# Attention weights computed with sources on the partitions in a four-block graph network

## The edit

For the four heads and the five wide attentions, the exponential's tile now has sources on its partitions and all 512 destinations along it. The transposes "trans" and the copies "place" of these attentions go. Two more broadcast rows are made by TensorE: the destination scores ("brow") and the shift of the softmax ("mrow"). The extremum per destination is still taken in the old orientation, its tile written as bf16 and not read; the four tiles of "max" come before one "shift". VectorE gets two steps on 128x512 tiles: "sub" takes the shift from the lifted scores ahead of the exponential, "cut" takes the minimum with the mask (0 or 2^100) behind it. All four tiles of "cut" precede the first product "gather". In the three layers the turns of a tile follow the last norm. The orders of all engines and the banks (MERGES) are new. The last attention (DOTS) keeps its old steps.

```diff
-BIG = 1e30
+BIG = 2.0 ** 100
...
+    def weighed(m):
+        do("lift", m, 0)
+        do("lift", m, 1)
+        for i in tiles:
+            do("sub", m, i)
+            do("soft", m, i)
+            if i + 2 < TILES:
+                do("lift", m, i + 2)
+            if i:
+                do("cut", m, i - 1)
+        do("cut", m, TILES - 1)
     def attention(m, after):
-        if m < DOTS:
-            do("rows", m)
+        do("rows", m)
+        do("brow", m)
+        for t in tiles:
+            do("max", m, t)
+        do("shift", m)
+        do("mrow", m)
+        weighed(m)
+        for t in tiles:
+            do("gather", m, t)
+            after(t)
...
-            for i in ((), (), (0,), (1, 2, 3))[t]:
+            for i in ((), (0,), (1,), (2, 3))[t]:
                 do("norm", k, i)
-                do("turn", turn, i)
+            if t == TILES - 1:
+                for i in tiles:
+                    do("turn", turn, i)
...
-    every = HEADS * TILES
...
-    for i in range(every):
-        h, t = divmod(i, TILES)
-        if i + 2 < every:
-            do("max", *divmod(i + 2, TILES))
-        if i + 1 < every:
-            do("shift", *divmod(i + 1, TILES))
-            do("lift", *divmod(i + 1, TILES))
-        do("soft", h, t)
-        do("trans", h, t)
-        if i:
-            do("place", *divmod(i - 1, TILES))
-            do("gather", *divmod(i - 1, TILES))
-        if first and (h, t) == (0, 2):
-            do("fold2")
-        if t == 1 and h + 1 < HEADS:
+    for h in range(HEADS):
+        weighed(h)
+        if h:
+            do("elu_exp", h - 1)
+            do("elu", h - 1)
+        if h + 1 < HEADS:
             do("rows", h + 1)
-        if t == 1 and h:
-            do("elu_exp", h - 1)
-        if t == 3 and h:
-            do("elu", h - 1)
-    do("place", HEADS - 1, TILES - 1)
-    do("gather", HEADS - 1, TILES - 1)
+        for t in tiles:
+            do("gather", h, t)
+            if first and (h, t) == (0, 0):
+                do("fold2")
+            if h + 1 < HEADS:
+                do("max", h + 1, t)
+                if t == 2:
+                    do("brow", h + 1)
+        if h + 1 < HEADS:
+            do("shift", h + 1)
+            do("mrow", h + 1)
...
+        def max_junk(u, m, t):
+            if m < HEADS:
+                return HX[u][:, :, HF:2 * HF].bitcast(BF16)[:, :, (t % 2) * HF:(t % 2 + 1) * HF]
+            place = V1[u][:, 2 * N + (t % 2) * (N // 2):2 * N + (t % 2 + 1) * (N // 2)]
+            return place.bitcast(BF16).rearrange("p (s d) -> p s d", d=P)
...
-                    m, t = n
-                    act.wait_ge(*by("DVE", "max", u, n, g))
-                    z = Z[u][:, t, :]
-                    act.activation(z, z, ACT.Prelu, bias=b_cols(u, m)[:, t:t + 1], scale=-1.0,
+                    m, i = n
+                    read = of = "brow", u, (m,), g
+                    if m == 0 and i >= 2:
+                        read = "values1", u, (T - 1,), g
+                    elif 0 < m <= HEADS:
+                        read = "gather", u, (m - 1, T - 1), g
+                    act.wait_ge(s_pe, max(product(*of)[1], product(*read)[1]))
+                    act.activation(Z[u][:, i, :], bank(*of)[:, :], ACT.Prelu, bias=a_cols(u, m)[:, i:i + 1],
                                    alpha=SLOPE).then_inc(s_act, 1)
                 elif name == "soft":
                     m, t = n
+                    z = Z[u][:, t, :]
                     if m < DOTS:
-                        act.wait_ge(*by("ACT", "lift", u, n, g))
-                    act.wait_ge(*by("DVE", "shift", u, n, g))
-                    z = Z[u][:, t, :]
-                    act.activation(z, z, ACT.Exp, bias=cols[u][:, m % 2, 2, t:t + 1],
-                                   scale=1.0 if m < DOTS else -1.0).then_inc(s_act, 1)
+                        act.wait_ge(*by("DVE", "sub", u, n, g))
+                        act.activation(z, z, ACT.Exp).then_inc(s_act, 1)
+                    else:
+                        act.wait_ge(*by("DVE", "shift", u, n, g))
+                        act.activation(z, z, ACT.Exp, bias=cols[u][:, m % 2, 2, t:t + 1],
+                                       scale=-1.0).then_inc(s_act, 1)
                 elif name == "place":
-                    m, t = n
                     act.wait_ge(*product("trans", u, n, g))
-                    act.activation(Z[u][:, t, :], bank("trans", u, n, g)[:, :], ACT.Copy).then_inc(s_act, 1)
+                    act.activation(Z[u][:, n[0], :], bank("trans", u, n, g)[:, :], ACT.Copy).then_inc(s_act, 1)
...
-                elif name == "rows":
+                elif name in ("rows", "brow"):
                     m = n[0]
                     if m < HEADS:
                         b = begin(by("DVE", "cols1", u, (), g))
@@ -868,23 +903,32 @@
                         b = begin(by("ACT", "values2", u, (T - 1,), g))
                     else:
                         b = begin(by("DVE", "score", u, (m - ATT_L1, T - 1), g))
-                    transposes(b, [a_cols(u, m)[:, t:t + 1].broadcast_to([P, P]) for t in range(T)])
+                    col = a_cols(u, m) if name == "rows" else b_cols(u, m)
+                    transposes(b, [col[:, t:t + 1].broadcast_to([P, P]) for t in range(T)])
+                elif name == "mrow":
+                    m = n[0]
+                    b = begin(by("DVE", "shift", u, n, g))
+                    transposes(b, [cols[u][:, m % 2, 2, t:t + 1].broadcast_to([P, P]) for t in range(T)])
...
-                    needs = [by("ACT", "place", u, n, g)]
+                    if m == DOTS:
+                        needs = [by("ACT", "place", u, (t,), g)]
+                        weights = [weightsT(u, t)[:, s, :] for s in range(T)]
+                    else:
+                        needs = [by("DVE", "cut", u, (m, T - 1), g)]
+                        weights = [Z[u][:, s, t * P:(t + 1) * P] for s in range(T)]
                     if m == 0 and t == 0:
-                        needs.append(by("POOL", "mask", u, (), g, "ones1"))
+                        needs += [by("POOL", "mask", u, (), g, "ones1"), by("ACT", "values1", u, (T - 1,), g)]
...
-                    c, z = cols[u][:, m % 2], Z[u][:, t, :]
-                    mask = (MT if m <= HEADS else MN)[u][:, t, :]
-                    of = ("rows", u, (m,), g) if m < DOTS else ("dots", u, (t,), g)
+                    c = cols[u][:, m % 2]
+                    if m == DOTS:
+                        if t == 0:
+                            dve.wait_ge(*by("POOL", "unmask", u, (), g))
+                        dve.wait_ge(*product("dots", u, (t,), g))
+                        dve.tensor_tensor_reduce(Z[u][:, t, :], bank("dots", u, (t,), g)[:, :], MN[u][:, t, :], -1.0,
+                                                 3e38, ALU.add, ALU.min, c[:, 0, t:t + 1]).then_inc(s_dve, 1)
+                        continue
                     if m == 0:
                         dve.wait_ge(*by("ACT", "maskT", u, (t // 2,), g))
-                    elif m == DOTS and t == 0:
-                        dve.wait_ge(*by("POOL", "unmask", u, (), g))
-
-                    read = of
-                    if m == 0 and t >= 2:
-                        read = "values1", u, (T - 1,), g
-                    elif 0 < m <= HEADS:
-                        read = "gather", u, (m - 1, t), g
-                    dve.wait_ge(s_pe, max(product(*of)[1], product(*read)[1]))
-                    dve.tensor_tensor_reduce(z, bank(*of)[:, :], mask, -1.0, 3e38, ALU.add, ALU.min,
-                                             c[:, 0, t:t + 1]).then_inc(s_dve, 1)
+                    if t >= 2:
+                        dve.wait_ge(*by("DVE", "max", u, (m, t - 2), g))
+                    dve.wait_ge(*product("rows", u, (m,), g))
+                    dve.tensor_tensor_reduce(max_junk(u, m, t), by_tile(bank("rows", u, (m,), g)[:, :]),
+                                             by_tile((MT if m <= HEADS else MN)[u][:, t, :]), 1.0, -3e38, ALU.add,
+                                             ALU.max, c[:, 0, t:t + 1]).then_inc(s_dve, 1)
                 elif name == "shift":
-                    m, t = n
+                    m = n[0]
+                    if m < DOTS:
+                        most, low, shift = (cols[u][:, m % 2, i, :] for i in range(3))
+                        dve.wait_ge(*by("DVE", "max", u, (m, T - 1), g))
+                        dve.tensor_tensor(low, most, b_cols(u, m), ALU.add).then_inc(s_dve, 1)
+                        dve.wait_ge(*by("DVE", name, u, n, g, "low"))
+                        dve.scalar_tensor_tensor(out=shift, in0=low, scalar=SLOPE, in1=low, op0=ALU.mult,
+                                                 op1=ALU.max).then_inc(s_dve, 1)
+                        continue
+                    t = n[1]
                     least, low, shift = (cols[u][:, m % 2, i, t:t + 1] for i in range(3))
                     dve.wait_ge(*by("DVE", "max", u, n, g))
```

(164 more changed lines are left out.)

164 lines of the change are left out of this document (47 added, 117 removed).

## What the kernel has to compute

```python
def attention_scores(s_src, s_dst, mask):           # blocks 0, 1 and 2
    e = leaky_relu(s_src[:, :, None] + s_dst[:, None, :], 0.2)
    return softmax(where(mask, e, -big), axis=sources)

h = relu(layernorm(x))
x = x + block0(h)   # 4 heads of width 128, elu, then one attention of width 256
h = relu(layernorm(x))
x = x + block1(h)   # 3 layers: attention, layernorm, feed-forward 256-1024-256, layernorm
h = relu(layernorm(x))
x = x + block2(h)   # one attention
h = relu(layernorm(x))
x = x + block3(h)   # attention whose scores are full products (h A) h^T
```

## Baseline

| what | value |
|---|---|
| median of three runs | 3389.7 us |
| profiled execution, its own time | 3390.56 us |
| its span in the trace | 3388.8 us |
| instructions | 47907 |
| ScalarE (ACT) busy | 2357.5 us (70%) |
| VectorE (DVE) busy | 1855.8 us (55%) |
| GpSimd (POOL) busy | 1346.5 us (40%) |
| mean TensorE clock granted | 0.992 of full |
| TensorE's share of the chain that ended last | 67% |

### Its profile

The page is one execution under the profiler, slowest core; times in us unless marked ns, Lnnn a source line. Parts: engine busy times, 40 slices in busy tenths (PEclk is TensorE's granted clock), DMA queues, the critical chain, the costliest instruction groups (busy, mean ns, idle before and its releaser), DMA issues.

```text
span 3388.8 us, 47907 instructions
## 1 busy us (share of the span) xinstructions
PE 3254.1 (96%) x15776; PEld 2424.8 (72%) x15776; DVE 1855.8 (55%) x6914; ACT 2357.5 (70%) x3955; POOL 1346.5 (40%) x3576
## 2 busy tenths in 40 slices
PE   7899999999999999999999999999999999999998
PEld 5776767767776777677777676877767776876765
DVE  5654535566654555665654447665545555654445
ACT  6687556868776676878685665887767876885454
POOL 3124543451434433342435544033544453233552
PEclk9899999999999999999999999999999999999999
DMA  5000000000000000000000001000000000000000
GB/s 193 1 1 1 1 12 21 7 32 26 1 1 19 13 7 19 26 13 7 26 1 1 1 20 49 14 13 1 1 19 14 1 22 29 14 7 1 7 7 19
DMA packets 42633, 56.56 MB, mean 17 GB/s; under 512 B 2577, under 2 KB 32145, under 8 KB 42385
## 3 DMA queue, kind: packets, MB, share of 16 engines
q1 hardware_dynamic: 42384, 53.51, 5.0%
HBM read 45.11 MB, written 8.39 MB: 16 GB/s over the span
## 4 chain that ended last, share of the span: by engine, by line
PE 67%; ACT 14%; DVE 9%; POOL 7%; issue 3%; DMA 0%; SPq 0%; DVEq 0%; ACTq 0%
PE ring L834 56%; PE ring L829 9%; ACT Z L779 2%; ACT Z L771 2%; ACT L779 2%; DVE Z L1049 2%; POOL norm_c L680 2%; ACT L796 2%; ACT Z L784 2%; DVE Z L1030 1%; DVE stats L1008 1%; ACT G L742 1%; ACT V L796 1%; POOL norm_c L682 1%; POOL norm_c L678 1%
## 5 line engine op out<-in xcount | busy, mean ns | idle before, releaser
L834 PE MATMUL ring<-HX,Z 128*128 128x257 f32 x3072 | 735.3, 383 | 9.5 <-ACT Z L784 8.1
L677 POOL TENSOR_TENSOR norm_c<-mv,c_eps 128x1 f32<-128x1 f32 x640 | 138.5, 216 | 1517.3 <-DVE mv L1010 1108.9
L834 PE MATMUL ring<-Z,FW 128*128 128x512 f32 x1536 | 699.0, 593 | 3.1 <-ACT V L796 1.6
L834 PEld LDWEIGHTS ring<-HX,Z 128*128 128x128 f32 x3072 | 561.5, 190 | 108.6 <-ACT Z L784 24.5
L779 ACT ACTIVATE Z<-Z,cols 128x512 f32<-128x512 f32 x640 | 457.2, 718 | 114.2 <-DVE cols L1063 45.4
L771 ACT ACTIVATE Z<-Z,ab 128x512 f32<-128x512 f32 x576 | 410.6, 716 | 92.2 <-DVE cols L1049 91.7
L834 PEld LDWEIGHTS ring<-Z,FW 128*128 128x128 f32 x1536 | 277.0, 190 | 264.5 <-issue 250.9
L742 ACT ACTIVATE G<-G,norm_c 128x256 f32<-128x256 f32 x384 | 229.7, 599 | 289.1 <-POOL norm_c L682 288.7
L829 PE MATMUL ring<-ident,Z 128*128 128x128 f32 x2560 | 383.9, 276 | 48.4 <-ACT Z L779 38.2
L829 PEld LDWEIGHTS ring<-ident,Z 128*128 128x128 f32 x2560 | 304.9, 142 | 167.3 <-ACT Z L779 83.8
L1078 DVE RECIPROCAL rden<-ring 128x1 f32<-128x1 f32 x640 | 105.1, 164 | 565.5 <-PE ring L834 563.5
(11 more groups left out here) (107 smaller groups left out, 5205.0 us busy)
## 6 DMA issues: line engine op xcount, KB each, us to landing
V<-in_adj SPq DMA_DIRECT2D x16, 1024.0 KB, 5.4
X<-in_x SPq DMA_DIRECT2D x16, 512.0 KB, 4.9
out<-G SPq DMA_DIRECT2D x16, 512.0 KB, 3.2
FW<-in_L_gnn_W SPq DMA_DIRECT2D x6, 1024.0 KB, 8.8
V<-in_L_gnn_W SPq DMA_DIRECT2D x16, 256.0 KB, 2.9
V<-in_L_gnn_attn SPq DMA_DIRECT2D x16, 256.0 KB, 3.2
W<-in_L_gnn_W SPq DMA_DIRECT2D x2, 512.0 KB, 7.2
s_row<-in_L_gnn_attn_w SPq DMA_DIRECT2D x6, 128.0 KB, 8.1
```

What stands on the lines that cost most here:

```text
L677: pool.tensor_tensor(c[:, 0, t:t + 1], mv[u][:, t, 1:2], c_eps[:, :], ALU.add).then_inc(s_pool, 1)
L834: ins = pe.matmul(b, left, right, start=(k == 0), stop=(k == len(lhs) - 1))
```

## On the chip

Run time stayed within half a per cent, up by 0.2%.

The changed kernel takes 3400.6 us (median of 20 runs, 3395.6 to 3404.1) against 3392.3 us (20 runs) of the kernel before: a ratio of 1.002, interval 1.0014 to 1.0026. It is slower by 8 us; 3280 us were forecast, between 3215 and 3365 us.

What follows compares the result with a forecast made beforehand. The prediction took TensorE to bound the kernel. From 3390 us it took 150 us of TensorE work and added 40 us of TensorE idle time: 3280 us, between 3215 and 3365 us, with a chance of 0.85 for faster.

Steps and rivals of the forecast that it cites:

- TensorE bounds the kernel, so less work on it shortens it: Whole kernel: TensorE is busy for 3254.1 of 3388.8 us, so what the change does to its work decides first.
- A net saving of 150 us on TensorE: In 144 attentions, 576 groups of transposes go (282 us) and 288 groups for the new rows come (132 us).
- ScalarE's saving: ScalarE loses 576 copies of 587 ns, 338 us, falling to about 2020 us; none of it counts by itself.
- VectorE at 2520 us: VectorE's 1856 us gain 822 for subtraction and minimum per tile, lose 156 of small column steps; still below TensorE.
- The other two units fill TensorE while one is in its chain: During a unit's attention the others mostly keep TensorE busy; its idle time grows from 135 to about 175 us.
- The sum: Whole kernel's time: 3390 us, less 150 of TensorE work, plus 40 of added idle time, gives 3280 us.
- The way to a slower kernel: VectorE's delays idle TensorE 1.4 us more in each of 144 attentions, 202 us: 3442 us; chance of slower 0.12.

## Looking back

### Why the prediction was wrong

The main cause: the change moved work from TensorE, which bounds the kernel, into a chain of VectorE steps, and what TensorE then loses to waiting and to its lower clock is a little more than it saves. TensorE's work, counted at full clock, fell by about 140 us; its idle time rose by 86 us (134.7 to 221.0) and its loss at the lower of its two clocks by about 67 us (23.9 to 91.2). The sum is the 13.5 us by which the profiled span grew (the medians of the times differ by 8 us). The added waiting is for VectorE: it ends 131.2 us of TensorE's waits where it ended 24.1 us before, ScalarE 81.0 us where it ended 101.2 us. With VectorE's two new steps (the subtraction of the softmax's shift and the minimum with the mask) cut to a quarter of their columns the changed kernel took 3324.6 us instead of 3400.6; with these two cut to 16 columns of 512 and the maxima to a quarter, 3293.1 us.

- *TensorE bounds the kernel, so less work on it shortens it.* Right in direction, not one for one. Leaving out half of the transposes of the kernel before, with half of the columns of their copies, took about 111 us of work off TensorE and 74 us off the time.
- *A net saving of 150 us on TensorE.* About right: some 140 us at full clock, an estimate that is loose by 10 to 30 us. TensorE's busy time fell by only 73 us, because some 67 us more of it went to the lower clock; busy time is not work.
- *ScalarE's saving counts for nothing by itself.* Not tested alone. ScalarE lost 390 us of work, and TensorE's waits for it fell by 20 us.
- *VectorE at 2520 us, 77% of the span, below TensorE.* The size was nearly right (2413 us, 71%), and so were the two new steps (680 and 705 ns). What was drawn from it was not: being below TensorE on average does not mean room. Past the first 400 us there are four windows of 200 us in which TensorE is busy for only 170 to 186 us, with a clock of 0.92 to 0.96, and in all four VectorE is busy for over 75% (154 to 162 us).
- *The other two units fill TensorE while one is in its chain, so that its idle time grows only to about 175 us.* This is the step that failed. It grew to 221 us. In the longest wait, 9.1 us, all three units were in an attention at once, and their steps stood behind each other on VectorE; there was no unit left to fill TensorE. The last minimum of an attention, which precedes its first product, accounts for 29 waits and 63.9 us. In the kernel before, the longest wait for an exponential was 1.7 us (the longest of all, for a normalised tile from ScalarE, 7.9 us).
- *The sum has no term for the clock.* This failed too. After the long wait eight products took 3.79 us, at a granted clock of 0.50, that took 1.90 us at the full clock; over the kernel the lower clock cost some 67 us more than before, nearly as much as the added idle time.
- *The way to a slower kernel: VectorE delays each attention, 202 us of idle time.* The right mechanism with too small a chance. Its size was not right: idle time grew by 86 us. Only with the clock, which it did not count, does the cost come to 154 us.

Of these 154 us, 100 went away when VectorE's steps were made as light as could be (1665 us busy, less than the 1855.8 us of the kernel before); about 53 us remained. Whether they belong to the chain without overlap or to the new orders was not separated, and stays open. The kernel before, with its old orders, half of its transposes gone and 448 us of steps that nothing waits for put on VectorE, took 3512.9 us, 112 us more than the changed kernel; that gives no sign against the new orders, but its load stands at other places, so it does not clear them.

The Trainium skill, "TensorE: Matmul & The Clock Gate", section "HAM oscillation — how this bites in real kernels", tells of a kernel whose TensorE falls back to half rate at every wait for a transfer. Here the granted clock was 0.50 in 38 stretches instead of 10, and the waits that the trace shows for TensorE are for VectorE and ScalarE; they are 141 in number, so not each of them led to such a stretch.

### What to carry to other kernels

When work is moved off the engine that bounds a kernel, look where the receiving engine is dense, not at its mean: an in-order engine that several units share fills up in bursts. Beside the idle time of TensorE, leave a term for work done at the lower clock after waits: here it was 67 us to 86 us of added idle time, and with VectorE loaded in the kernel before 38 to 107. It is no fixed share: 329 us of filling steps on VectorE, behind new steps cut to a quarter, added 34 us of idle time and nothing at the lower clock. And a saving on the bounding engine comes back in part as waiting even where VectorE has no more to do: of 111 us less work, 74 us were gained.

### What the runs showed of the hardware

A TensorE that waited for 3.16 us ran the next eight transposes in 1.97 us, at a granted clock that fell to 0.50 during the wait, where eight take 1.03 us at the full clock. By the estimate above the kernel as a whole, with TensorE busy for 94% of the span, lost 91 us to the clock, 2.7% of its time. VectorE's steps on 128x512 tiles last 680 to 707 ns in the records but start every 0.60 us in a train of them (five subtractions in 3.08 us), so their records overlap.
